# One-hot rows of the sources: every second group stored in the first convolution and loaded in the other four

**Profile.** One profiled execution on the slowest core, in us unless ns is written; L12 is line 12 of the kernel. 1 busy time (PEld: TensorE's weight loads), 2 busy tenths in 40 slices (PEclk: granted clock), 3 DMA queues, 4 the chain that ended last, 5 costly groups with the idle time before them and its releaser, 6 DMA issues. The chain is left out here.

```text
span 12299.6 us, 163032 instructions
## 1 busy us (share of the span) xinstructions
PE 9706.4 (79%) x41851; PEld 6736.1 (55%) x41851; DVE 10562.7 (86%) x18258; ACT 8283.7 (67%) x16345; POOL 7947.9 (65%) x6242
## 2 busy tenths in 40 slices
PE   3888888888886079968995688887899589958995
PEld 1333333333332067756774577776677477747774
DVE  5999999999998978757875799996899689968996
ACT  2777777777776057746774588884677467746774
POOL 5555555555554268877886766662688668867886
PEclk6666666666666589989997899997999799979997
DMA  2444444444444232212221111110444244424442
GB/s 74 175 178 176 180 176 175 179 177 180 175 176 159 78 96 78 77 50 83 77 77 43 53 45 44 44 44 16 121 119 119 71 122 119 121 69 124 119 121 67
DMA packets 621652, 1345.84 MB, mean 109 GB/s; under 512 B 258391, under 2 KB 406638, under 8 KB 545102
## 3 DMA queue, kind: packets, MB, share of 16 engines
q1 hardware_dynamic: 420894, 1101.95, 24.3%
q0 software_dynamic: 200624, 242.28, 9.9%
HBM read 617.23 MB, written 726.45 MB: 109 GB/s over the span
## 5 line engine op out<-in xcount | busy, mean ns | idle before, releaser
L570 POOL DMA_INDIRECT h<-in_x,idx x1568 | 2081.0, 1327 | 1622.8 <-DMA efT<-in_edge_attr_t 869.4
L651 ACT ACTIVATE PX<-PX,h 128x16 f32<-128x16 f32 x12544 | 2509.6, 293 | 6.4
L600 PE MATMUL PS<-M,minus_ident 128*128 128x512 f32 x1568 | 1422.0, 1033 | 320.5 <-DVE M L685 320.5
L1853 PE MATMUL PS<-mhr,lhs 128*128 128x392 f32 x6272 | 1262.3, 357 | 229.7 <-DVE lhs L2022 229.0
L1820 POOL DMA_INDIRECT myg<-node_table,mix x784 | 1096.9, 1399 | 481.9 <-issue 244.1
L1381 PE MATMUL PS<-every_weight,dstf 112*128 112x144 f32 (+1 forms) x8960 | 1263.4, 284 | 158.2 <-DVE dstf L1482 157.8
L1381 PEld LDWEIGHTS PS<-every_weight,dstf 112*128 112x128 f32 x8960 | 1227.8, 192 | 289.4 <-DVE dstf L1482 182.7
L1918 ACT ACTIVATE mhr<-mhb 128x1568 fp32r<-128x1568 bf16 x784 | 1141.7, 1505 | 291.8 <-DVE mhb L2011 279.7
L1853 PEld LDWEIGHTS PS<-mhr,lhs 128*128 128x128 f32 x6272 | 1149.2, 193 | 318.5 <-ACT mhr L1918 256.4
L588 PE MATMUL PS<-waug,efT 17*128 17x256 f32 x6272 | 1041.7, 534 | 267.2 <-DVE e L663 245.5
L588 PEld LDWEIGHTS PS<-waug,efT 17*128 17x128 f32 x6272 | 612.0, 251 | 1002.2 <-issue 467.5
(11 more groups left out here) (422 smaller groups left out, 21859.4 us busy)
## 6 DMA issues: line engine op xcount, KB each, us to landing
softmax_maxima<-M SPq DMA_DIRECT2D x196, 1024.0 KB, 3.9
softmax_denominators<-ST SPq DMA_DIRECT2D x196, 1024.0 KB, 3.9
softmax_numerators<-ST SPq DMA_DIRECT2D x196, 1024.0 KB, 6.1
r0rb<-pick_b SPq DMA_DIRECT2D x56, 512.0 KB
r0ra<-pick_a SPq DMA_DIRECT2D x56, 512.0 KB, 3.7
r1rb<-pick_b SPq DMA_DIRECT2D x56, 512.0 KB
r1ra<-pick_a SPq DMA_DIRECT2D x56, 512.0 KB, 3.7
c0rb<-pick_b SPq DMA_DIRECT2D x56, 512.0 KB
```

What stands on the lines that cost most here:

```text
L570: PO.indirect_dma_start(h[b.k][:, at(q), :], None, io["x"], bass.IndirectOffsetOnAxis(ap=idx[b.k][:, q:q + 1], axis=0))\
L600: mm = PE.matmul(PS[0:CH, 4 + n, :], minus[:, :], M[b.k % 2][:, n::4, :], start=False, stop=True)
L651: act = S.activation(PX[b.k][:, 1, t, D * i:D * i + D], PX[b.k][:, 0, t, D * i:D * i + D], ACT.Copy, scale=h[b.k][:, t, i:i + 1])
L1853: mm = PE.matmul(PS[:, 6 + k, 0:A7 // 2], lhs[(G * b.k + q) % 2][:, 2 * two + r, part, :], hr[(2 * G * b.k + j) % 4][:, r, k * A7 // 2:(k ...
```

**Starting point.**

| | us |
|---|---|
| median of 3 runs | 12305.33 (12304.47 to 12306.59) |
| the profiled execution's own time | 12300.82 |
| its span | 12299.6 |
| PE busy | 9706.4 (79%) |
| DVE busy | 10562.7 (86%) |
| ACT busy | 8283.7 (67%) |
| POOL busy | 7947.9 (65%) |
| widening of the one-hot rows (ACT, L1412) | first and last start: r0 4377.5 to 5423.5, r1 5565.3 to 6612.2, c0 8648.8 to 9705.0, c1 9877.4 to 10933.6, c2 11102.3 to 12156.9 |

**Reference program.**

```python
def rgcn_conv(x, src, dst, edge_type, W, root, bias):
    x_src = x[src]
    msg = 0
    for r in range(8):
        msg = msg + where((edge_type == r)[:, None], x_src @ W[r], 0)
    cnt = zeros((num_nodes, 8)).at[dst, edge_type].add(1.0)
    norm = 1.0 / maximum(cnt[dst, edge_type], 1.0)
    return segment_sum(msg * norm[:, None], dst) + x @ root + bias

def _nnconv(x, src, dst, edge_attr, ew, eb, rw, rb):
    W = (edge_attr @ ew + eb).reshape(E, 16, 16)
    msg = einsum('ei,eio->eo', x[src], W)
    return segment_sum(msg, dst) + x @ rw + rb
# the two relational convolutions are r0, r1; the three others c0, c1, c2
```

**Modification.** In r0 each group with an odd number is, after it was widened, also written from the one-hot buffer to DRAM, by a DMA that ScalarE issues; r0 makes all its one-hots as before, in four buffers of two groups each. In r1, c0, c1 and c2, VectorE makes only the even groups, 512 columns at a time, and ScalarE issues the loads of the odd groups from DRAM, three groups ahead of their widening. Each of the four buffers there holds one group. The change adds `stored_rows`, `keep_rows`, `load_rows` and `kept`. The diff, cut to its core:

```diff
@@ -150,6 +150,7 @@
         flags = dram("edge_flags", (CH, T, 3))
         coefs = dram("type_coefficients", (CH, T, 8))
         typed = dram("source_and_type", (CH, T), I32)
+        hots_d = dram("one_hot_rows_of_sources", (NBC * HG // 2, 128, 2, KT, 512), BF16)
         x_rows = dram("node_rows", (NP, D))
         x_first = dram("rows_where_runs_begin", (E, D))
         aggd = dram("agg_by_source", (8 * A7, D))
@@ -1243,9 +1244,14 @@
         c_kp, c_cr, c_run, c_tp = (Since(sem(n)) for n in ("c_kp", "c_cr", "c_run", "c_tp"))
         h_oh, h_cv, h_g, h_mk, h_sel = (Since(sem(n)) for n in ("h_oh", "h_cv", "h_pg", "h_mk", "h_sel"))
         c_gs = [[Since(x) for x in pair(n)] for n in ("c_typed_rows", "c_rows")]
+        h_ld = [Since(x) for x in l_st]
+        for x in h_ld:
+            x.base = 32 * NB0 // U0
         LOOP = dict(n=NBC, tb=TBC)
 
         def conv(no, name, edge, both=False):
 
 
 
@@ -1253,6 +1259,7 @@
 
             L = ExitStack()
             R = 9 if both else 8
+            make = no == 0 and not both
             Y0 = 0 if both else NG
             NSC, NTR = (6, 13) if both else (0, 6)
             index_c = src_c if both else typed
@@ -1264,14 +1271,19 @@
             run = [sb(f"{name}run{k}", [CH, D, TBC], F32, L) for k in TWO]
             turned = [sb(f"{name}turned{k}", [CH, TBC, D], F32, L) for k in TWO]
             kp = [sb(f"{name}kp{k}", [CH, D, TBC], F32, L) for k in TWO]
-            hb = [sb(f"{name}hb{k}", [128, KT, 1024], BF16, L) for k in TWO]
+            hb = [sb(f"{name}hb{k}", [128, 2 if make else 1, KT, 512], BF16, L) for k in range(4)]
             hot_ = [sb(f"{name}hot{k}", [128, KT, 512], F32R, L) for k in TWO]
             ra = [sb(f"{name}ra{k}", [128, 2048], I16, L) for k in TWO]
             rb2 = [sb(f"{name}rb{k}", [128, 2048], I16, L) for k in TWO]
+            def kept(q):
+                return q % 2 == 1
             LAG = 2 if both else 1
             mx = [dstf[0:A9 * D, 512 * k:512 * k + 512] for k in range(1 + LAG)]
             c_g = c_gs[both]
             sums_c = sums[0:E, :].rearrange("(p t) f -> p t f", p=CH)
+            KEPT = 16 * sum(kept(q) for q in TWO)
 
             def groups(b, more):
                 return b.count(HG, more)
@@ -1404,12 +1416,34 @@
                 loop(PE, body, **LOOP, first=first)
 
             def conv_scalar():
+                def stored_rows(b, q):
+                    rows = hots_d[bass.ds(b.i * HG + (b.k * (HG // 2) + q // 2), 1), :, q % 2, :, :]
+                    return rows.rearrange("a p c e -> (a p) c e")
+                def keep_rows(b, q):
+                    if make and kept(q):
+                        S.dma_start(stored_rows(b, q), hb[q // 2][:, q % 2, :, :]).then_inc(h_ld[q // 2].sem, 16)
+                def load_rows(b, q):
+                    if q >= HG:
+                        b, q = b.on(1), q - HG
+                    if make or not kept(q) or not b.exists():
+                        return
+                    if due(n := groups(b, q - 3)):
+                        S.wait_ge(*h_cv.at(n))
+                    S.dma_start(hb[q % 4][:, 0, :, :], stored_rows(b, q)).then_inc(h_ld[q % 4].sem, 16)
                 def widen(b, q):
-                    S.wait_ge(*h_oh.at(b.count(4 * KT, KT * (q // 2) + KT)))
+                    if make or not kept(q):
+                        S.wait_ge(*h_oh.at(b.count(4 * KT, KT * (q // 2) + KT)))
+                    else:
+                        S.wait_ge(*h_ld[q % 4].at(b.count(32, 16 * (q // 4) + 16)))
                     if due(n := groups(b, q - 1)):
                         S.wait_ge(*h_g.at(n))
-                    at = 512 * (q % 2)
-                    S.activation(hot_[q % 2][:, :, :], hb[q // 2 % 2][:, :, at:at + 512], ACT.Copy).then_inc(h_cv.sem, 1)
+                    S.activation(hot_[q % 2][:, :, :], hb[q // 2 if make else q % 4][:, q % 2 if make else 0, :, :], ACT.Copy)\
+                        .then_inc(h_cv.sem, 1)
+                    keep_rows(b, q)
 
                 def copy_always(b, q):
                     if both:
@@ -1436,6 +1470,8 @@
                                 widen(nx, p + 1)
                         elif nx and nx.on(1).exists():
                             widen(nx.on(1), 0)
+                        if nx:
+                            load_rows(nx, p + 4)
                         if p < 3 and b:
                             copy_always(b, HG - 3 + p)
                         if p == 1 and b and b.on(-1).exists():
@@ -1446,6 +1482,8 @@
                             copy_always(nx, p - 3)
 
                 def first(b):
+                    for q in range(4):
+                        load_rows(b, q)
                     widen(b, 0)
                     steps(b, None)
 
@@ -1453,20 +1491,33 @@
                     steps(b.on(1) if b.on(1).exists() else None, b)
 
                 loop(S, body, **LOOP, first=first, last=turn)
+                if make:
+                    for k in range(4):
+                        S.wait_ge(*h_ld[k].at(KEPT * NBC))
 
             def conv_vector():
                 def one_hot(b, j, c):
                     if j > 3:
                         b, j = b.on(1), j - 4
                     if not b.exists():
                         return
+                    at = 1024 * (j % 2)
                     if c == 0:
                         if j % 2 == 0:
                             V.wait_ge(*h_rb[j // 2].at(b.count(16, 16)))
-                        if due(n := groups(b, 2 * j - 2)):
+                        if make:
+                            if due(n := groups(b, 2 * j - 6)):
+                                V.wait_ge(*h_cv.at(n))
+                            if due(n := b.count(KEPT, 0)):
+                                V.wait_ge(*h_ld[j].at(n))
+                        elif due(n := groups(b, 2 * j - 3)):
                             V.wait_ge(*h_cv.at(n))
-                    V.tensor_scalar(hb[j % 2][:, c, :], rb2[j // 2][:, 1024 * (j % 2):1024 * (j % 2) + 1024], pick[:, c:c + 1], None,
-                                    ALU.is_equal).then_inc(h_oh.sem, 1)
+                    if make:
+                        to, of = hb[j][:, :, c, :], rb2[j // 2][:, at:at + 1024].rearrange("p (g e) -> p g e", g=2)
+                    else:
+                        to, of = hb[2 * j % 4][:, 0, c, :], rb2[j // 2][:, at:at + 512]
+                    V.tensor_scalar(to, of, pick[:, c:c + 1], None, ALU.is_equal).then_inc(h_oh.sem, 1)
 
                 def one_hots(nx, p, n):
 
@@ -1650,6 +1701,8 @@
                 of.base += 16 * NBC // 2
             for of in h_ra + h_rb:
                 of.base += 16 * NBC
+            for k in range(4):
+                h_ld[k].base += (KEPT if make else 32 * kept(k)) * NBC
             for of in c_g:
                 of.base += 16 * NG * NBC // 2
             for of, per in ((c_sc, NSC), (c_pr, HG), (c_al, HG * both), (c_tr, NTR), (c_msg, 2), (c_kp, 1), (c_cr, 1), (c_run, 1),
```

**After the run.** The kernel now needs 1.7% less time.

The changed kernel takes 12098.55 us (median of 4 runs, 12086.42 to 12101.47) against 12305.96 us (12304.47 to 12309.84): 207 us less, a ratio of 0.9829 with a 95% interval of 0.9812 to 0.9846. The forecast was 12075 us, with a range of 11950 to 12290.

What follows compares the result with a forecast made beforehand. The Pool's gathers with their issue gaps were taken as the limit, VectorE and TensorE nearly full. From 12305 us, 270 us came off for shorter gathers and 40 us went back for loads, issues and stores: 12075 us, range 11950 to 12290.

Steps and rivals of the forecast that it cites:

- the gather of 1.64 us: In the second edge-feature convolution, a gather starting 0.25 us into a one-hot; one with no one-hot running takes 0.95 us.
- How much the gathers would shorten: Four loading convolutions: a third of some 8.2 us stretching per block goes, 2.6 us, as fewer gathers start inside a one-hot.
- the sum: Whole kernel: 12305 - 270 + 40 = 12075 us, the 270 being 2.4 us gained in each of 112 blocks.
- What the narrower one-hots save VectorE: 28 half-wide one-hots per block at 0.22 us instead of 0.40: 5 us less, from 36.2 to about 31 us.
- The 40 us taken back: Added back for waits on the loads, ScalarE's added issues, and the stores in the first convolution: 40 us.
- TensorE's limit: TensorE's 34.7 us per block, with the Pool's block falling to 35.0 us, just above it.
- The way to a slower end: Gather length not set by one-hots; DMA delays gathers and widening 1 us in 140 blocks, about 12445 us; slower 0.11.

**Why the prediction was right.**

**The main cause.** The Pool (GpSimd) sets the length of a block, before and after. In 300 us of c1 its gather issues and the gaps between them add up to 300.6 us before and 299.9 us after; the sum can pass 300 because a gather at the edge counts whole. The change touches no gather, but with one-hots of half the width on VectorE the mean gather falls from 1.276 to 1.198 us in c1, which over 24 gathers is 1.9 us per block. The four loading convolutions (r1, c0, c1, c2) give 52 to 55 us each, 215 us together, of which 11 us are lost again elsewhere in the profiled executions (204 us between their spans). That the Pool is the limit is shown by leaving out four of the 24 gathers of each block, with VectorE, TensorE and ScalarE at their full work: the changed kernel then took 11835.09 us, the kernel before 12038.18 us.

**That the gathers follow which VectorE operations they meet, and not how full VectorE is,** was forecast, and holds where VectorE has room. The changed kernel with 4.2 us of products fed from PSUM added to VectorE's work in each block took 12074.68 us, no longer than the 12098.55 us without them. With about as much added in one-hots, and everything else left as it is, it took 12231.05 us. In r1, where VectorE is not full in either, the gathers took 1.087 us with the added products and 1.230 us with the added one-hots, and the convolution 941 and 1032 us. In c1, where the added products filled VectorE (299.8 of 300 us), VectorE took over as the limit, and the convolution took 1021.6 instead of 1005.5 us.

**What holds a gather up** was read wrongly. The forecast blamed the one-hot in which a gather starts, and read the gather of 1.64 us as lasting until the addition behind the one-hot was nearly done. By those same rows the gather ended at 10435.92 us and the addition at 10435.11, 0.81 us earlier. The trace shows this as the pattern: of the 310 gathers of c1 above 1.05 us before the change, 198 ended 0.81 to 0.83 us after the end of an addition or a product of two SBUF tensors, 53 at the same distance after a one-hot and 26 ended some 0.75 us after the scan. A gather that starts within a one-hot is often held until the operation behind the one-hot has ended too. Fewer gathers do start within a one-hot in c1 (137 of 632 instead of 327), but not in r1 (37 of 672 instead of 43), and r1 gained as much. What shrank in both is the time for which a long gather is held: the gathers above 1.05 us went from 310 to 284 in c1 and from 239 to 235 in r1, and their mean from 1.64 to 1.54 us and from 1.83 to 1.61 us. So the direction was right and the account of it only in part.

**How much the gathers would shorten** was taken too high. The time by which the 24 gathers of a block exceed those that are not held (some 8 us) was forecast to fall by a third, 2.6 us per block. It fell by 1.9 us, about a quarter. That is about 215 us over the four convolutions, where the sum had 270 us.

**What the narrower one-hots save VectorE** was 28 x (0.40 - 0.26) = 3.9 us per block, not 5 us: the next operation starts 0.26 us after a half-wide one-hot, not 0.22. It did not set the time, as the Pool stayed the limit. The block of the Pool, forecast to fall from 37.6 to 35.0 us, fell from 37.9 to 36.0 in c1. The 37.6 us was given as the length of its 24 gathers, which by the rows cited is 24 x (1.291 + 0.30) = 38.2 us.

**The 40 us taken back** for loads, ScalarE's issues and stores were not needed. With two loads per convolution instead of 112 the changed kernel took 12089.29 us, its ratio to the kernel before 0.9833 against 0.9829; the DMA share in c1 fell from 0.72 to 0.41, and VectorE, TensorE and the Pool were as busy as with the loads. The storing convolution r0 got no longer (1050.6 to 1047.7 us). A gain taken 55 us too high and a cost taken some 30 us too high partly cancelled. That the end came within 24 us of 12075 is to that extent luck.

**TensorE's limit**, put at 34.7 us per block from its busy time before, is 33.7 us: with 20 gathers per block the changed kernel's edge-feature convolutions took 944 us with TensorE busy 300 of 300 us. The busy time of a stretch in which TensorE waits overstated it; the granted clock there was 0.97, against 1.00 with 20 gathers, and what share of the 1.0 us is the clock's is not taken apart.

**The way to a slower end**, that the gathers' length has nothing to do with the one-hots and the DMA traffic delays them, did not come: in c1 the gathers were shorter with 227 GB/s moving than with 119 before the change, and as long as with 126 in the changed kernel without its loads.

What stays open: which gathers get past an operation and which are held by it. In r1 of the kernel before, the 28 gathers that started in a PSUM-fed operation and had a one-hot beside them 0.33 us later took 1.98 us on average, in c1 the 61 of that kind 0.95 us. No run here shifts the two engines against each other, so how much of the gain comes from the one-hots being shorter and how much from VectorE's other operations starting at other moments is not shown. Nor is it shown why the kernel with added one-hots gave back about 140 us and not all 207; its gathers in the loading convolutions are 1.227 to 1.266 us, not quite those of before.

**What to carry to other kernels.**

Add the gaps between an engine's instructions to their busy time before calling it idle: a Pool at 80% busy with 0.3 us behind each of its gather issues was the limit here. Where indirect DMAs from the Pool set the pace, what VectorE executes beside them can change their length, and trading one-hots or other SBUF-to-SBUF work for plain DMA loads can pay through the Pool, even where VectorE has time to spare. Before trimming more of one engine, leave out part of another's work once: a run with four gathers fewer per block showed both limits, the Pool's and the one behind it.

**What the runs showed of the hardware.**

- Adding work made a convolution faster: seven PSUM-fed products of 0.69 us per block in r1 brought its mean gather from 1.176 to 1.087 us and the convolution from 996.8 to 941.2 us. (In c1, where they filled VectorE, the convolution took 16 us longer.)
- A gather held up by VectorE ended at a nearly fixed distance behind the end of an operation: 0.81 to 0.83 us after an addition or product of two SBUF tensors or after a one-hot (251 of the 310 gathers above 1.05 us in c1 before the change, 240 of 284 after), and 0.75 us after the scan (26 and 27).
- A gather with nothing or only PSUM-fed work beside it in its first 0.94 us took 0.94 to 0.96 us (1225 of them in the four loading convolutions before and after), plus a gap of 0.30 us. One that met the scan of 2.0 us from its start took 2.5 to 2.6 us in c1.
- 100 GB/s more of plain loads left the gathers as they were: gathers 1.197 us without and 1.198 us with the loads in c1.
- The granted TensorE clock was 0.97 in c1 before and 1.00 after (1.00 is 2.4 GHz, the upper of its two levels), with TensorE busy 276.6 of 300 us before and 285.5 after. As the Pool set the block, its length does not show this: 24 gathers with their gaps account for it at both clocks.
